# A graph network's edge count: destination one-hots for four tiles by one fp16 comparison of two tensors

**Trace summary.** One profiled execution on the slowest core, in us unless ns is written; L12 is line 12 of the kernel. 1 busy time (PEld: TensorE's weight loads), 2 busy tenths in 40 slices (PEclk: granted clock), 3 DMA queues, 4 the chain that ended last, 5 costly groups with the idle time before them and its releaser, 6 DMA issues.

```text
span 3359.7 us, 52794 instructions
## 1 busy us (share of the span) xinstructions
PE 2244.0 (67%) x12987; PEld 1792.7 (53%) x12988; DVE 1780.6 (53%) x4809; ACT 446.3 (13%) x1075; POOL 1924.6 (57%) x2151
## 2 busy tenths in 40 slices
PE   1777776959676666666666764467677676776773
PEld 1111113949435666655555652467677676776773
DVE  7888887272425343443434434455555555555556
ACT  0544444333220000000000002000000000000001
POOL 2877770000017777777777771776666766677640
PEclk6555557979896666667666675555555555555555
DMA  3000000000043222222222222232222222222210
GB/s 52 0 0 0 0 0 0 0 1 0 38 148 61 57 60 57 60 58 60 60 57 60 58 55 61 74 81 66 67 65 67 77 67 67 64 67 77 56 32 20
DMA packets 184854, 163.97 MB, mean 49 GB/s; under 512 B 136895, under 2 KB 150957, under 8 KB 184813
## 3 DMA queue, kind: packets, MB, share of 16 engines
q0 software_dynamic: 51584, 107.40, 13.0%
q1 hardware_dynamic: 133229, 56.05, 6.7%
HBM read 145.93 MB, written 17.41 MB: 49 GB/s over the span
## 4 chain that ended last, share of the span: by engine, by line
PE 28%; issue 22%; POOL 21%; DVE 15%; PEld 6%; DVEq 4%; DMA 3%; ACT 1%; SPq 0%; PEldq 0%; POOLq 0%; ACTq 0%
POOL arena L562 20%; PE ps L1599 13%; PEld ps L1448 6%; PE ps L1600 4%; DVE arena L895 3%; DVE arena L747 2%; DMA arena<-tab,idx_two 2%; PE ps L1490 2%; DVE arena L903 1%; DVEq L887 1%; PE ps L1404 1%; PE ps L1554 1%; DVE arena L1147 1%; DVE arena L1238 1%; PE ps L1440 1%
## 5 line engine op out<-in xcount | busy, mean ns | idle before, releaser
L562 POOL DMA_INDIRECT arena<-tab,idx_two x806 | 774.1, 960 | 741.3 <-issue 735.2
L580 POOL DMA_INDIRECT arena<-tab,idx_two x806 | 811.7, 1007 | 419.8 <-issue 298.5
L1404 PE MATMUL ps<-arena 128*128 128x128 f32 x3224 | 681.7, 384 | 344.3 <-DMA arena<-tab,idx_two 240.7
L1599 PE MATMUL ps<-arena 128*128 128x128 f32 x1660 | 635.8, 487 | 331.1 <-issue 282.7
L1404 PEld LDWEIGHTS ps<-arena 128*128 128x128 f32 x3224 | 601.4, 282 | 424.8 <-issue 424.7
L1599 PEld LDWEIGHTS ps<-arena 128*128 128x128 f32 x1660 | 447.0, 329 | 344.1 <-issue 341.7
L881 DVE TENSOR_SCALAR arena<-wide,rel 128x256 f32<-128x256 f32 x806 | 252.4, 386 | 555.5 <-PE ps L1404 555.1
L1600 PEld LDWEIGHTS ps<-arena 128*128 128x128 f32 x1660 | 453.5, 333 | 0.0
L1510 PE MATMUL ps<-arena 128*128 128x350 bf16 x806 | 307.2, 485 | 139.8 <-DVE arena L895 96.4
L527 POOL TENSOR_SCALAR arena<-wide_b,arena 128x128 bf16<-128x128 bf16 x496 | 313.2, 645 | 91.7 <-PE ps L1510 78.6
L1600 PE MATMUL ps<-arena 128*128 128x4 f32 x1660 | 354.7, 284 | 0.0
(11 more groups left out here) (217 smaller groups left out, 1746.9 us busy)
## 6 DMA issues: line engine op xcount, KB each, us to landing
arena<-tab,idx_two POOLq DMA_INDIRECT x1612, 2.5
arena<-dst_lo_row SPq DMA_DIRECT2D x31, 832.0 KB, 4.4
tab<-arena SPq DMA_DIRECT2D x26, 512.0 KB, 2.6
arena<-in_edge_attr_dram SPq DMA_DIRECT2D x30, 208.0 KB, 3.9
tab<-arena SPq DMA_DIRECT2D x1, 1716.0 KB, 9.9
arena<-in_dst_dram SPq DMA_DIRECT2D x4, 338.0 KB
out_dram<-X SPq DMA_DIRECT2D x1, 896.0 KB
out_dram<-X SPq DMA_DIRECT2D x1, 640.0 KB
```

Source lines behind the costliest of these rows:

```text
L562: pool.indirect_dma_start(out=xg[:, k, :], out_offset=None, in_=tab2, in_offset=bass.IndirectOffsetOnAxis(ap=idx_two[:, s, k:k + 1], axis= ...
L580: pool.indirect_dma_start(out=xg3[s][:, k, :], out_offset=None, in_=tab3, in_offset=bass.IndirectOffsetOnAxis(ap=idx_two[:, s, k:k + 1], a ...
L1404: return pe.matmul(acc[:, bass.ds(b * P + w * P, P)], one, xg[:, k, :], start=False, stop=False, skip_group_check=True)
L1599: pe.matmul(acc[:, bass.ds(b * P + w * P, P)], one, xw3[:, k, :], start=False, stop=False, skip_group_check=True)
```

**Starting point.**

| | before |
|---|---|
| median of 3 runs | 3366.69 us (3365.05 to 3369.24) |
| the profiled execution: time / span | 3361.53 us / 3359.7 us |
| mean granted clock of TensorE over the span | 0.609 |
| destination one-hots, first to last start | 84.2 to 511.2 us |
| last addition to the count starts | 512.8 us |
| busy from 300 to 400 us: TensorE, VectorE, ScalarE, GpSimd | 71.71, 88.74, 47.58, 74.59 us |
| granted clock from 300 to 400 us | 0.50 (the 1.2 GHz level) |

**Task.**

```python
# layer 0 (GCN), with self loops added
msg = h[row] * norm[:, None]
agg = segment_sum(msg, col, num_segments=n) + b
# layer 1 (mean of neighbours)
agg_sum = segment_sum(x[src], dst, num_segments=n)
deg = segment_sum(ones_like(dst), dst, num_segments=n)
x + 0.5 * agg_sum / maximum(deg, 1.0)[:, None]
# layer 2 (relations) and layer 3 (attention over edges) follow
```

**Modification.** The 26 comparisons of an iteration, each of one tensor of 350 column numbers with one code per edge, become 7: six for four tiles and one for the last two. Each compares two fp16 tensors: the column numbers, stored four times side by side, and the codes of the four tiles, repeated over the 350 columns. The tiles lie innermost in the result, so that TensorE reads a tile's one-hot at a step of four elements (two in the last). The results lie in seven buffers, some of them in Hn, which is free in this stage. TensorE now waits once per two pairs for destination one-hots. VectorE issues the comparison for the next four tiles in front of every even pair's addition, and the first one of the next iteration in front of pair 12's. The codes are cast to fp16 once ahead of the loop.

```diff
@@ -151,14 +151,21 @@
         slabs = [left[:, slab_at[n]:slab_at[n] + SLAB[n] // 2].bitcast(BF) for n in range(2)]
         slab_sets = [slabs, [arena[:, slab_at[n]:slab_at[n] + SLAB[n] // 2].bitcast(BF) for n in range(2)]]
         deg_row = arena[0:1, 0:BW]
+        Hn_flat = Hn[:, :, :].rearrange("p b d -> p (b d)")
+        quad = HI * W * 4 // 2
+        quad_oh = [arena[:, q * quad:(q + 1) * quad] for q in range(4)]
+        quad_oh += [Hn_flat[:, q * quad:(q + 1) * quad] for q in range(2)]
+        quad_oh += [Hn_flat[:, 2 * quad:2 * quad + quad // 2]]
+        quad_oh = [a.bitcast(BF).rearrange("p (n k) -> p n k", k=4 if q < NP // 2 else 2) for q, a in enumerate(quad_oh)]
+        wide4 = Hn_flat[:, 3 * quad:4 * quad].bitcast(F16).rearrange("p (n k) -> p n k", k=4)
+        code16 = arena[:, 4 * quad:4 * quad + T // 2].bitcast(F16)
+        assert 4 * quad + T // 2 <= NPAD and 4 * quad <= NPAD
         src_oh = arena[:, 2 * NPAD:2 * NPAD + K * P // 2].bitcast(BF).rearrange("p (k n) -> p k n", k=K)
-        pair_at = (0, 2 * NPAD + K * P // 2)
-        at = pair_at[1] + NP * HI * W // 2
+        at = 2 * NPAD + K * P // 2
         slo_buf = carve(K)
         slo_act = carve(K)
         away = carve(P).bitcast(BF).rearrange("p (k n) -> p k n", k=2)
         assert at <= ARENA - HI * BW // 4
-        pair_oh = [arena[:, a:a + NP * HI * W // 2].bitcast(BF).rearrange("p (s n) -> p s n", s=NP) for a in pair_at]
         sq = oh.rearrange("p k w -> p (k w)")[:, 0:NPAD].rearrange("p (b d) -> p b d", d=D)
         t2_stage = xg.rearrange("p k d -> p (k d)")[:, 0:2 * R * D].rearrange("p (s n) -> p s n", s=2)
 
@@ -213,7 +220,6 @@
         base_row = sb("base_row", [1, T // 2], I32)
         base_f = arena[0:1, 2 * T:2 * T + T // 2]
         io_c = sb("io_c", [P, HI * W], I32)
-        wide_c = sb("wide_c", [P, HI * W], F16)
         total = sb("total", [1, 1])
         flag = sb("flag", [1, 1], I32)
         ones_b = sb("ones_b", [P, 1], BF)
@@ -335,7 +341,7 @@
         s_base = sem("pair_bases_loaded")
         s_bc = sem("pair_bases_spread")
         s_cnt0 = sem("counts_zeroed")
-        s_po = sem("pair_onehots")
+        s_po = sem("quad_onehots")
         s_so = sem("source_onehots")
         s_ao = sem("source_onehots_by_act")
         s_away = sem("distances_written")
@@ -803,7 +809,7 @@
                 step(dve.memset(head[h * C:(h + 1) * C, h:h + 1], 1.0))
             step(dve.memset(sdst[:, :, :], 0.0))
             dve.wait_ge(s_io, 7)
-            step(dve.tensor_copy(wide_c[:, :], io_c[:, :]))
+            step(dve.tensor_copy(wide4, io_c[:, :].unsqueeze(2).broadcast_to([P, HI * W, 4])))
             step(dve.tensor_copy(part[:, :], io_p[:, :]))
             step(dve.tensor_copy(wide[:, :], io_w[:, :]))
             step(dve.tensor_copy(wide_b[:, :], io_w[:, :]))
@@ -852,6 +858,7 @@
             step(dve.scalar_tensor_tensor(code[:, :], hi[:, :], float(W), code[:, :], ALU.mult, ALU.add))
             step(dve.scalar_tensor_tensor(code[:, :], code[:, :], 1.0, inside[:, :], ALU.add, ALU.mult))
             ts(code[:, :], code[:, :], 1.0, None, ALU.subtract)
+            step(dve.tensor_copy(code16, code[:, :]))
             mark("index_cols")
 
             dve.wait_ge(s_scr, 16 * (2 * G + 4))
@@ -889,12 +896,12 @@
                     engines=(DVE,), min_val=0, max_val=N - 1,
                     skip_runtime_bounds_check_because="destinations are nodes")[1]
 
-            def pair_onehots(i, p):
-                dve.wait_ge(s_pm, NP * i + p + 1)
-                for k in (2 * p, 2 * p + 1):
-                    last = dve.tensor_scalar(pair_oh[k % 2][:, p, :], wide_c[:, :], code[:, bass.ds(i * K + k, 1)], None,
-                                             ALU.is_equal)
-                last.then_inc(s_po, 1)
+            def quad_onehots(i, q):
+                n = min(4, K - 4 * q)
+                dve.wait_ge(s_pm, NP * i + min(2 * q + 2, NP))
+                dve.tensor_tensor(quad_oh[q], wide4[:, :, 0:n],
+                                  code16[:, bass.ds(i * K + 4 * q, n)].unsqueeze(1).broadcast_to([P, HI * W, n]),
+                                  ALU.is_equal).then_inc(s_po, 1)
 
             def add_pair(i, p, regs):
                 dve.wait_ge(s_pm, NP * i + p + 1 + NP)
@@ -907,15 +914,14 @@
             def pair_step(i, more=True):
 
                 for p in range(NP):
-                    if p + 2 < NP:
-                        pair_onehots(i, p + 2)
-                    elif more:
-                        pair_onehots(i + 1, p + 2 - NP)
+                    if p % 2 == 0 and p + 2 < NP:
+                        quad_onehots(i, p // 2 + 1)
+                    elif p == NP - 1 and more:
+                        quad_onehots(i + 1, 0)
                     if p % 4 == 0:
                         regs = load_bases(i, p)
                     add_pair(i, p, regs)
-            pair_onehots(0, 0)
-            pair_onehots(0, 1)
+            quad_onehots(0, 0)
             with dve.Fori(0, IT - 1) as i:
                 pair_step(i)
             pair_step(IT - 1, more=False)
@@ -1502,13 +1508,14 @@
                         pe.wait_ge(s_so, len(BY_POOL) * i + BY_POOL.index(p) + 2)
                     else:
                         pe.wait_ge(s_ao, len(BY_ACT) * i + BY_ACT.index(p) + 2)
-                    pe.wait_ge(s_po, NP * i + p + 1)
+                    if p % 2 == 0:
+                        pe.wait_ge(s_po, (NP + 1) // 2 * i + p // 2 + 1)
 
                     free = NP * i + p + 1 + (8 if p < NP - 8 else 0 if p < 8 else NP - 8)
                     pe.wait_ge(s_pa, free)
                     for k in range(2):
                         last = pe.matmul(ps[:, (p % 8) * BK:(p % 8) * BK + HI * W], src_oh[:, 2 * p + k, :],
-                                         pair_oh[k][:, p, :], start=(k == 0), stop=(k == 1))
+                                         quad_oh[p // 2][:, :, 2 * (p % 2) + k], start=(k == 0), stop=(k == 1))
                     last.then_inc(s_pm, 1)
             pe.wait_ge(ready["counted"], 1)
             zero_psum()
```

**Estimate beforehand.** VectorE was taken to bound the edge count: 5.25 us of comparisons, 5.6 of additions and 1 of waits make 11.9 us an iteration instead of 13.8. Over 31 iterations about 50 us go: 3318 us, range 3280 to 3390.

**Effect.** The kernel now needs 0.66% more time.

The changed kernel takes 3387.68 us (median of 20 runs) against 3367.98 us for the kernel before in runs beside it: a ratio of 1.0066, with a 95% interval of 1.0048 to 1.0084. The profiled execution took 3380.27 us with a span of 3378.5 us. Some executions of either kernel take some 26 to 32 us longer than the rest (three of 20 here and two of 20 before), which shifts a median where they are many.

The account below looks back on a forecast made before the run.

Parts of the forecast that it names:

- the third step that failed: Whole kernel: the change acts in the edge count, 84.2 to 513.3 us, about 50 us less; no other stage is priced.
- the comparison's price: VectorE, edge count: a comparison of 1,400 elements at half the f32 price, 0.73 us, some 0.8 with the start.
- 13 additions at 0.43 us: VectorE, edge count: the 13 additions of an iteration take 5.6 us, at 0.43 each as read from an undisturbed stretch.
- 1 us of waits: VectorE, edge count: waits left per iteration, since long comparisons hide part of the window bases' loads; 10.9 becomes 11.9 us.
- GpSimd's 16 one-hots at 0.645 us: GpSimd, edge count: 16 one-hots of 0.645 us each allow an iteration of 10.5 us.
- a rival: Edge count: GpSimd locked out during each comparison, 9.8 + 5.2 = 15 us an iteration, 3405 us; chance 0.08.
- The matmul that reads every fourth element: TensorE, edge count: a third rival, that reading every fourth element may slow it down; no size or chance given.

**Why the prediction was wrong.**

Forecast was 3318 us, 50 less than before, by cheaper comparisons on VectorE, the engine that set the pace of the edge count. Measured were 3387.68 us, 20 more. The stated range, 3280 to 3390 us, takes this in at its very edge, and by luck: nothing that the forecast counted on led there. Two things happened. The count took 4.9 us longer (425.0 to 429.9) in place of some 50 less, since additions now stand in a row and GpSimd's one-hots became slower. And the stages behind it, which the edit leaves alone, took 14.6 us longer (2846.9 to 2861.5).

**The main cause of the 20 us is the place of TensorE's later instructions.** The change takes six waits out of TensorE's loop in the count, so every later instruction of TensorE stands six places earlier. Six increments of an unused semaphore behind the loop, with the loop left as changed, brought the time from 3387.68 to 3375.99 us, and the same six waits put back into the loop brought it to 3373.5 us. Measured against the kernel before beside each, the loss falls from 19.7 us to 6.4 and to 10.8, so 9 to 13 us go with the place. In the profiled executions the matmuls of the relations (layer 2) went from 101.6 us at a granted clock of 0.85 to 92.7 us at 0.94 with the increments (before: 92.2 us at 0.94), and the attention loop from 1165.5 to 1162.9 us (before: 1163.2). Of eleven kernels that were profiled, all four with 2,802 instructions on TensorE have an attention loop of 1165.5 to 1165.8 us and 2861.5 to 2890.5 us after the count; all seven with 2,808 have 1162.5 to 1163.2 us and 2846.9 to 2856.0 us. The clock of the relations overlaps a little between the two groups (101.6 us at 0.85 occurs in one execution of a kernel of the longer program too), so it is not the place alone that sets it.

The traces show what goes with that clock. All eleven start the relations at the 1.2 GHz level. Before, the clock rose 4.4 us after their start and first fell again after 86.4 us; in the changed kernel it rose after 3.6 and fell after 51.4; with the increments, after 4.4 and 79.5. In ten of the traces an earlier rise (4.4 down to 3.1 us) goes with an earlier fall (86.4 down to 37.2 us) and a longer stage (92.2 up to 107.7 us). In the eleventh, the kernel before with six waits fewer, the clock rose only after 8.2 us and fell after 11.6, and the stage took 130.4. So tenths of a microsecond in when the stage starts relative to the clock's rise go with 9 to 15 us of its length. How six instructions move that moment, no run shows. The prediction put every stage but the count at no change, since the edit does not touch them; that was the third step that failed, by 14.6 us.

**Right: the comparison's price.** It was put at 0.8 us for 1,400 elements, and takes 0.80 to the start of what follows. From 700 to 1,400 elements its length rises from 0.520 to 0.880 us, 0.51 ns an element; with the codes in f32 it rises from 0.869 to 1.610 us, 1.06 ns an element. The Trainium skill, "VectorE: DVE Perf Modes", tier table, gives tensor_tensor on 16-bit SBUF operands twice the rate of f32; the trace agrees, with one of the operands repeated over the 350 columns.

**The step that failed: 13 additions at 0.43 us.** The sum for an iteration was 5.25 us of comparisons, 13 additions at 0.43 us and 1 us of waits, 11.9 us. The 0.43 was read from a stretch in which a comparison stood between any two additions. In the kernel's code each addition waits for the one before it, since the two windows of the count may overlap. With one comparison for two pairs, two additions stand in a row, and the second starts 0.71 us after the first. The trace of before had that price too, at the end of the count, where no comparison is left between the last additions (512.13 to 512.84):

```profile
512.13 0.52 DVE L903 TENSOR_TENSOR arena<-arena,ps 128x350 f32 x1 [0.19 <-DVE arena L903]
512.84 0.52 DVE L903 TENSOR_TENSOR arena<-arena,ps 128x350 f32 x1 [0.19 <-DVE arena L903]
```

Six times an iteration that is 6 x 0.28 = 1.7 us, and times 31 it is 52 us, the whole forecast gain. With GpSimd relieved of two pairs, an iteration took 13.48 us; the forecast of 11.9 with 1.7 added gives 13.6. The other way round, with comparisons of two tiles, one between any two additions, and the same relief, the count took 400.9 us in place of 416.9, and the kernel 3341.06 us, 0.9925 of the kernel before. The count gained 16 us and not 52. By the times from start to start, two short comparisons cost more than a long one (0.86 against 0.80 us, some 12 us in the count), and waits that the long comparison and the additions in a row had hidden took the rest, an estimated 24 us: the idle time behind the loads of the bases alone rose from 14.0 to 24.0 us.

**The second step that failed: GpSimd's 16 one-hots at 0.645 us.** That GpSimd would be locked out during each comparison was named as a rival, at 15 us an iteration and 3405 us, and given 0.08. The argument against it was that the comparisons of before varied little beside a busy GpSimd. It looked at the wrong engine. The engine that loses is GpSimd: its one-hot of 0.59 us takes 1.30 us where it meets the comparison, and up to 2.06 us where the comparison lasts 1.61; beside an addition of one SBUF and one PSUM tensor it keeps its 0.59. The one-hots of before were a sign (shortest/median/longest ns):

```profile
L527 POOL TENSOR_SCALAR arena<-wide_b,arena x496: 591/614/922, 85.3 to 501.0; 128x128 bf16<-128x128 bf16 x166
```

By their start and end in the trace, those that met no comparison lasted 602 ns at most, so comparisons of one SBUF tensor went with longer one-hots too, if less. That the second SBUF input makes the difference, and not the length or another trait of the comparison, is therefore argued and not shown: no run changed the input alone, and a kernel that was to read the second input from PSUM has no measured time. In the changed kernel 16 one-hots took 0.832 us each in place of the 0.645 in the forecast, and GpSimd was 95.7% busy while an iteration took 13.9 us, against the 10.5 that the forecast allowed it. Relieving it shortened the count by 13.0 us with comparisons of four tiles (429.9 to 416.9) and by 15.5 us with comparisons of two (416.4 to 400.9), while the same relief in the kernel before shortened it by 0.7. The Trainium skill, "SBUF — State Buffer", two separate sides, tells of an exclusive lock between VectorE and GpSimd for VectorE operations with two SBUF inputs, held for a whole instruction by whoever starts first. For GpSimd the trace agrees. For VectorE it does not: the comparison lasted 0.87 to 1.07 us beside a GpSimd that was never idle for long, so it hardly waited for the one-hots of 0.59 us.

**Not the cause.** The matmul that reads every fourth element is no slower (483 against 485 ns). The other waits, the loads of the bases among them, cost about the 1 us an iteration that was left for them: with GpSimd relieved, 61.4 us of idle time stood in front of additions, and some 35 of it (186 times 0.19 us) between additions in a row, which leaves 26 us or 0.8 an iteration. A later end of the count alone does not do it: 3.8 us of casts behind the count of the kernel before cost 5.5 us.

So the 20 us are 5 us in the count and the rest behind it, of which 9 to 13 go with six instructions of TensorE. Without those, the change is slower by 6.4 us (3375.99 against 3369.59 us, with the increments) or 10.8 us (3373.5 against 3362.66 us, with the waits put back), since two limits, additions in a row (13.5 us an iteration) and GpSimd (13.9), took the place of the 13.74 us of before.

**What to carry to other kernels.**

When two short operations of an engine are merged into a long one, look at what stood between them: operations that depend on each other may now stand in a row, and the spacing read from the old order no longer holds. When an operation of VectorE gets a second SBUF input, price the GpSimd work beside it as its own time plus what it overlaps. And when stages change that an edit does not touch, compare first when their granted clock rises and falls, and shift the program by a few idle instructions before explaining the rest.

**What the runs showed of the hardware that was not expected.**

Six instructions more or fewer on TensorE ahead of the relations (layer 2) went with a granted clock there of 0.94 or 0.85, and in one kernel 0.66 (130.4 us in place of 92.2 for the same matmuls). Over ten traces the length of that stage followed when the clock rose after its start: 92.2 us where it rose after 4.4 us, 107.7 where after 3.1. On VectorE, what comes behind an addition starts 0.43 us after it if it is an independent comparison, and 0.71 us after it if it is an addition that waits for the first. One-hots of GpSimd were lengthened by VectorE's comparison of two SBUF tensors by 0.7 us, and not at all by an addition of one SBUF and one PSUM tensor (0.59 us). Beside comparisons of one SBUF tensor they took 0.92 us at most.
